# A sixteen-stage decoder on one core: the barrier between stages replaced by waits on rows and banks, and the next stage's first normalisation issued before the last residual addition

**Profiler page.** One profiled execution on the slowest core, in us unless ns is written; L12 is line 12 of the kernel. 1 busy time (PEld: TensorE's weight loads), 2 busy tenths in 40 slices (PEclk: granted clock), 3 DMA queues, 4 the chain that ended last, 5 costly groups with the idle time before them and its releaser, 6 DMA issues.

```text
span 3880.4 us, 88421 instructions
## 1 busy us (share of the span) xinstructions
PE 3013.2 (78%) x33512; PEld 2300.5 (59%) x33512; DVE 2256.3 (58%) x6293; ACT 1475.3 (38%) x2818; POOL 1253.4 (32%) x1353
## 2 busy tenths in 40 slices
PE   6886998689977986887688875966999759566592
PEld 5665776467754764665566654744767448444372
DVE  3565776668855454454477775445676454465544
ACT  2332443344432432343355542534666215202141
POOL 3553222100013353222133337143333043510445
PEclk9998998999988997999899986987999659886696
DMA  6000000000000230000100002220000113200132
GB/s 236 3 3 9 2 2 13 7 6 6 4 32 22 88 81 18 3 3 24 53 9 9 9 16 63 70 59 10 2 2 1 41 33 94 73 7 31 41 107 73
DMA packets 135416, 132.47 MB, mean 34 GB/s; under 512 B 25728, under 2 KB 113792, under 8 KB 134016
## 3 DMA queue, kind: packets, MB, share of 16 engines
q1 hardware_dynamic: 118656, 93.60, 7.6%
q0 software_dynamic: 16384, 33.59, 2.9%
HBM read 69.44 MB, written 57.67 MB: 33 GB/s over the span
## 4 chain that ended last, share of the span: by engine, by line
PE 62%; DVE 17%; ACT 9%; issue 7%; POOL 3%; DMA 1%; DVEq 0%; SPq 0%; POOLq 0%; ACTq 0%
PE banks L664 7%; ACT arena L1454 6%; DVE arena L1477 4%; PE banks L1258 4%; PE banks L1271 4%; PE banks L685 4%; PE banks L1228 3%; PE banks L1276 3%; PE banks L1738 3%; PE banks L2672 3%; PE banks L1709 3%; PE banks L1677 2%; PE banks L1700 2%; PE banks L674 2%; PE banks L1671 2%
## 5 line engine op out<-in xcount | busy, mean ns | idle before, releaser
L1477 DVE TENSOR_REDUCE arena<-banks 128x16 f32<-128x2048 f32 x128 | 289.5, 2262 | 305.3 <-PE banks L1258 305.3
L1115 POOL DMA_INDIRECT arena<-yd,arena x256 | 246.6, 963 | 321.2 <-DMA yd<-arena 247.2
L1957 POOL TENSOR_TENSOR arena<-arena 128x1024 f32<-128x1024 f32 x128 | 242.6, 1901 | 283.9 <-DVE arena L1923 283.9
L664 PE MATMUL banks<-weights,arena 128*128 x1120 | 328.2, 411 | 0.2
L1454 ACT ACTIVATE arena<-banks 128x1024 f32<-128x1024 f32 x256 | 248.2, 1021 | 182.8 <-PE banks L1276 182.8
L1487 DVE RECIPROCAL arena<-banks 128x256 f32<-128x256 f32 x128 | 223.4, 1748 | 130.9 <-PE banks L1317 70.2
L2192 POOL TENSOR_TENSOR t_var_eps<-t_meanvar,eps 128x4 f32<-128x4 f32 (+1 forms) x144 | 28.4, 197 | 818.0 <-DVE t_meanvar L2183 817.7
L774 ACT ACTIVATE arena<-banks 128x256 f32<-128x256 f32 (+2 forms) x320 | 124.0, 387 | 360.4 <-PE banks L664 357.8
L2069 POOL TENSOR_TENSOR var_eps<-meanvar,eps 128x4 f32<-128x4 f32 (+1 forms) x80 | 15.8, 197 | 703.6 <-DVE meanvar L2047 683.5
L984 DVE TENSOR_TENSOR arena<-arena,banks 128x176 f32<-128x176 f32 (+2 forms) x240 | 102.2, 426 | 223.4 <-ACT arena L774 219.1
L685 PE MATMUL banks<-weights,arena 128*128 (+2 forms) x1440 | 217.5, 279 | 2.4 <-ACT arena L786 1.7
(11 more groups left out here) (280 smaller groups left out, 7335.3 us busy)
## 6 DMA issues: line engine op xcount, KB each, us to landing
arena<-xd SPq DMA_DIRECT2D x320, 64.0 KB
yd<-arena SPq DMA_DIRECT2D x160, 128.0 KB
xd<-zeros SPq DMA_DIRECT2D x4, 4352.0 KB, 28.3
weights<-in_w_L_ffn SPq DMA_DIRECT2D x1, 4372.5 KB, 13.7
arena<-yd,arena POOLq DMA_INDIRECT x256, 2.5
weights<-in_w_L_ffn SPq DMA_DIRECT2D x1, 3076.0 KB, 11.3
xd<-x_state,arena POOLq DMA_INDIRECT x192, 2.2
weights<-in_w_L_ffn SPq DMA_DIRECT2D x1, 2980.5 KB, 10.3
```

The costliest lines, as they stand in the source:

```text
L664: ins = eng.matmul(dst, b.xt[:, k % 2, :], w[:, bass.ds(at + n * inner, inner)], start=True, stop=True)
L1115: eng.indirect_dma_start(b.g[:, at % G_RING, k, :], None, yd[0:(i // GROUPS + 1) * HALF * P, :], bass.IndirectOffsetOnAxis(b.slot_y[:, n:n ...
L1477: eng.tensor_reduce(b.max[:, n % 2, :].rearrange("p (g s) -> p g s", g=4)[:, :, 0:4], b.s[:, :, :, :], AX_X, ALU.max).then_inc(sem["s_max" ...
L1957: eng.tensor_tensor(probs, probs, bcast(b.rec[:, n % 2, hs], 2, P), ALU.mult)\
```

**Old kernel.**

- median of three runs: 3875.63 us (3863.5 to 3886.42)
- the profiled execution: 3882.2 us, of which the span from the first to the last instruction is 3880.4 us
- busy PE / DVE / ACT / POOL: 3013.2 / 2256.3 / 1475.3 / 1253.4 us
- granted TensorE clock: 0.885 of full speed over the span
- chain that ended last, by engine: PE 62%, DVE 17%, ACT 9%, issue 7%, POOL 3%, DMA 1%

**Task.**

```python
x = layernorm(x + L0_attn(x))              # window of 32, 16 heads of 8
x = ...                                    # L0: self + mlp, cross(ctx) + mlp, each with its own norms
x = layernorm(x + L0_ffn(x))               # 8 experts, 2 per row, and a shared one
x = ...                                    # L1: attention + mlp
x = layernorm(x + L1_cross(x, ctx)); x = layernorm(x + L1_ffn(x))
x = layernorm(x + L2_attn(x)); x = layernorm(x + L2_cross(x, ctx)); x = layernorm(x + L2_ffn(x))
x = layernorm(x + L3_attn(x)); x = layernorm(x + L3_cross(x, ctx)); x = layernorm(x + L3_ffn(x))
```

**Patch.**

`part_start` goes. At the start of stage l TensorE waits for the weights and for `tail_read` of the last group of stage l-1; ScalarE waits for the weights alone; VectorE waits for the weights and for all `tail_done` of its own; POOL waits for nothing. Where TensorE reads the state itself, it waits before each group's transposes for `tail_done` of the rows that it reads (`rows_done`). Where stage l normalises its input and is of the kind "heads" or "experts", VectorE and POOL do the front of its group 0 within stage l-1, before the last residual addition (`dve_early_front`, `pool_early_front`). On SP the loads of context for group 0 (in L1_cross for groups 0 and 1) come before the load of the following stage's weights, which alone still waits for all `tail_done`. The kind "narrow", which no stage of `PARTS` uses, is deleted.

```diff
-def run_tailed(eng, steps, front, body, tail):
+def run_tailed(eng, steps, front, body, following, tail):
...
     body(steps - 1, True, False)
+    following()
     tail(steps - 1)
...
-        def part_start(eng, l):
+        def weights_here(eng, l):
+            eng.wait_ge(weights_in[l % 2], 16 * (l // 2 + 1))
+
+        def results_read(eng, l):
             if l:
-                eng.wait_ge(sem["tail_done"], all_tails(l - 1))
...
+                eng.wait_ge(sem["tail_read"], afters[l - 1]["tail_read"](batch // parts[l - 1]["group"], 0))
+
+        def rows_done(eng, l, upto):
+            if l:
+                g = parts[l - 1]["group"]
+                eng.wait_ge(sem["tail_done"], afters[l - 1]["tail_done"]((upto + g - 1) // g, 0))
+
+        def early_front(l):
+            return l < len(parts) and parts[l]["kind"] in ("heads", "experts") and bool(parts[l]["norm_eps"])
+
+        def dve_early_front(eng, l):
+            if early_front(l):
+                rows_done(eng, l, parts[l]["group"])
+                dve_front_stats(eng, l, 0)
+                dve_front_norm(eng, l, 0)
+
+        def pool_early_front(eng, l):
+            if early_front(l):
+                pool_front_rstd(eng, l, 0)
...
             def transposed_x(j):
                 shared_bank()
+                rows_done(eng, l, 2 * j + 2)
...
-                for j in range(3):
+                for j in range(int(l > 0), 3):
                     dve_front_stats(eng, l, j)
                     front_norm(j)
...
+            dve_early_front(eng, l + 1)
             tail_add(groups - 1)
...
+            def spare_block(l):
+                if l:
+                    eng.wait_ge(sem["tail_done"], all_tails(l - 1))
+                if l + 1 < len(parts):
+                    load_weights(l + 1)
...
-                if l:
-                    eng.wait_ge(sem["tail_done"], all_tails(l - 1))
-
-                if l + 1 < len(parts):
-                    load_weights(l + 1)
+                if p["ctx"] != "normed":
+                    results_read(eng, l)
+                if not p["ctx"]:
+                    spare_block(l)
...
                     load_ctx(0, True)
+                    spare_block(l)
```

More of the change, by code:

```diff
@@ L1583, in mask @@
                 ins.then_inc(sem["p_mask"], 1)
-            for j in range(3):
+            for j in range(int(early_front(l) and l > 0), 3):
                 pool_front_rstd(eng, l, j)
@@ L2558, in pool_narrow @@
-        def pool_narrow(eng, l):
-            after, b = afters[l], NarrowBuffers()
-            twice = parts[l]["name"] == "L0_attn"
-            def spread_k(j, e):
-                eng.wait_ge(sem["qk_ev"], after["qk_ev"](j, e + 1))
-                for half in range(2):
-                    hs = slice(8 * half, 8 * half + 8)
-                    eng.tensor_tensor(b.kb[:, e, hs, :], bcast(b.kq[:, e, 0, :], 1, 8),
-                                      bcast(const("heads16")[:, hs], 2, P), ALU.mult)\
-                       .then_inc(sem["kb_ready"], 1)
-            def front(j):
-                pool_front_rstd(eng, l, j)
-                spread_k(j, 0)
-                spread_k(j, 1)
-            def body(i, before, more):
-                if more:
-                    pool_front_rstd(eng, l, i + 1)
-                    spread_k(i + 1, 0)
-                if before:
-                    pool_tail_rstd(eng, l, i - 1)
-                if before and twice:
-                    pool_tail_rstd(eng, l, i - 1, 1)
-                if more:
-                    spread_k(i + 1, 1)
-            def tail(i):
-                pool_tail_rstd(eng, l, i)
-                if twice:
-                    pool_tail_rstd(eng, l, i, 1)
-            run_tailed(eng, batch // 2, front, body, tail)
@@ L2878, in front, with first, following @@
                 pool_front_rstd(eng, l, j)
+            def first(j):
+                if not early_front(l):
+                    front(j)
+            def following():
+                pool_early_front(eng, l + 1)
             def tail(i):
@@ L2890, in body @@
                     front(i + 1)
-            run_tailed(eng, batch // 4, front, body, tail)
+            run_tailed(eng, batch // 4, first, body, following, tail)
         class SingleBuffers:
@@ L3026, in body, with following @@
                     dve_tail_norm(eng, l, i - 1)
-            run_tailed(eng, batch // 4, front, body, tail)
+            def following():
+                dve_early_front(eng, l + 1)
+            run_tailed(eng, batch // 4, front, body, following, tail)
         class CosineBuffers:
@@ L3158, in body, with following @@
                     dve_tail_norm(eng, l, i - 1)
-            run_tailed(eng, batch // 4, front, body, tail)
+            def following():
+                dve_early_front(eng, l + 1)
+            run_tailed(eng, batch // 4, front, body, following, tail)
         @block.tensor
         def _(eng):
+            first_start(eng)
             for l, p in enumerate(parts):
-                part_start(eng, l)
-                {"lines": pe_lines, "narrow": pe_narrow, "experts": pe_experts,
+                weights_here(eng, l)
+                results_read(eng, l)
+                {"lines": pe_lines, "experts": pe_experts,
                  "single": pe_single, "cosine": pe_cosine,
```

321 lines of the change are left out of this document (35 added, 286 removed).

**Estimate beforehand.** TensorE, busiest and most of the chain of waits, sets each boundary's cost. Savings 10.4 + 8.0 + 22.8 + 11.0 + 1.9 = 54.1 from 3882.2 give 3828.1; 6.6 below is 3821 us, own range 3803 to 3841, wider range 3785 to 3856.

**After the run.** Faster: a run takes 1.4% less time than it did.

The changed kernel takes **3816.56 us**, the median of four runs (3813.64 to 3835.26), against 3875.03 for the kernel before (four runs, 3863.5 to 3886.42): a ratio of 0.9862, 95% interval 0.9828 to 0.9897, so 1.4% faster. The forecast was 3821. The profiled execution took 3813.64, of it 3811.9 in the span.

What follows compares the result with a forecast made beforehand.

Steps and rivals of the forecast that it cites:

- L0_cross's 3.9: Boundary L0_mlp1 to L0_cross: early front and earlier context load let ScalarE start at 773.05 instead of 777.00, 3.9 us saved.
- six waits at L2106: Transposes of MLP, single and cosine stages: two of six barrier waits, behind L1_ffn and L2_ffn, only look like the barrier's.
- L1_attn's, 7.4 for 3.3: Boundary L0_ffn to L1_attn: 0.8 from the transposes and the front fitting an idle stretch of 2.50, 3.3 us saved.
- The clock into L1_cross, 1.9: Start of L1_cross: with 0.8 us of idle, the first 16 matmuls run at the upper clock level, 1.9 us saved.
- elsewhere I count nothing: Boundaries other than into L1_cross: ScalarE's evictions leave gaps behind the first transposes, so no clock gain is counted.
- L0_ffn, 6.1: Into L0_ffn TensorE moves by 6.93 less 0.8, and VectorE has room for it: 6.1 us saved.
- L3_cross, 4.0: First k projection of L3_cross: its context wait of 3.96 us goes, part of 11.0 for the two single stages.
- The waits, nothing: 56 added TensorE waits in five stages: taken as 0, with 3 us in the range; rival 1.11 each, 3884, chance 0.05.
- VectorE takes it back: Rival: VectorE, still waiting for every tail, sets starts of L1_cross, L2_attn, L0_ffn and singles; about 3846 us, chance 0.13.
- The context does not come early: Rival, single stages: SP reaches the load no sooner, 11.0 go, 3832 us; chance 0.07, shared with a clock falling back.
- More clock: Rival: L2_cross runs as L3_cross did (3809 us), and L3_cross may gain as much again (3797); chance 0.13.
- fewer gaps can only help: Argument for the clock rival, from the Trainium skill: activity releases the throttled clock, so the time would be that rival's.

Runs made afterwards that it cites:

- E1: The changed kernel without the early front, all relaxed waits kept: 3825.2 us, ratio 0.986 to the kernel before.
- E2: The changed kernel with the context of the two single stages loaded behind the next stage's weights again: 3835.73 us, ratio 0.9886 to the kernel before.
- E3: The changed kernel with TensorE again waiting for all tails of the stage before: 3838.6 us, ratio 0.9894 to the kernel before.
- profile 1: The first profile of the changed kernel, from its profiled execution of 3813.64 us.
- E4: The changed kernel with each of its 56 added row waits on TensorE written eleven times: 3821.68 us, ratio 0.9874 to the kernel before.
- E0: The changed kernel again, unedited, for a second profile: 3812.14 us, ratio 0.9838 to the kernel before.
- E5: The kernel before with only the early context loads of the two single stages, all barriers kept: 3860.58 us, ratio 0.9964 to the kernel before.
- E9: The changed kernel with ScalarE's wait for VectorE's clearing moved later in L0_self and L1_attn: 3824.98 us, ratio 0.9866 to the kernel before.
- profile 2: The second profile of the changed kernel, taken with the unedited rerun, which measured 3812.14 us.
- E8: The changed kernel with next-group statistics ahead of the last output's addition in the MLP loops, normalisation after: 3762.89 us, ratio 0.972 to the kernel before.
- E7: The changed kernel with the next group's statistics and normalisation ahead of the last output's addition in every MLP body: 3779.99 us, ratio 0.9759 to the kernel before.

**Why the prediction was right, and where it was not.**

**The starts.** Each term but the clock's is the start column, to within 0.4: the change does at each boundary what the forecast counted, 52.4 of 52.2 without the clock. E1, E2 and E3 undo a part each and the starts go back by those terms: 16.4, 11 and 22.6. With the 2.7 that L0_cross keeps in E1, that is the whole of the start column. Of L0_cross's 3.9, two thirds are the context and one third the early front (E1), as its wait of 2.62 said. One reading ahead of the sum was wrong and changes nothing in it: of the six waits at L2106 one, behind L2_ffn, only looks like the barrier's, not two; the one behind L1_ffn is at another line, L1664.

**The first tails: the sum agrees, its terms do not.** From the forecast to the first tails of profile 1 the terms miss by up to 4.6, in all by 13.0 one way and 12.7 the other. That these cancel to 54.5 is luck. The largest surplus is L1_attn's, 7.4 for 3.3, and it is the clock's: E2 and E4 start this stage just as early, but their first tails gain only 3.5 and 3.6, at a granted clock of 0.80 instead of 0.86. The stretch from the last but one tail of L0_ffn to the first of L1_attn, in the changed kernel and in E4 (columns as in E0):

```profile
1470.50:1533.50 63.00, 40.95 (x759) 32.44 (x761) 29.12 (x82) 20.02 (x40) 14.22 (x20) 0.86 0.04 11
```

```profile
1462.70:1529.40 66.70, 44.84 (x759) 34.73 (x761) 29.09 (x81) 20.02 (x40) 14.22 (x20) 0.80 0.03 10
```

There is luck in the time too. The forecast set the new median 6.6 below its sum, as the median before lies below its profile; but profile 1 is the fastest of its four runs, 2.9 below their median. So the two profiles differ by 68.6 and the medians by 58.5.

**The clock into L1_cross, 1.9: wrong.** The 16 matmuls did come to the upper level, 3.78 to 2.02. The 16 behind them gained 0.6 as well (2.58 to 1.95). But I stopped counting there, and the clock fell at the value projections, between whose groups TensorE is idle for 0.73: four groups at 2.04 to 2.05 instead of 1.10, 0.95 each from start to start, and 32 matmuls at 3.78 instead of 2.06 give back 5.5, where the profile of before had drawn the upper level. Against E3 and E5, which drew the lower level one group later, the loss is one group's. The other missed side of the same step is "elsewhere I count nothing": into L0_mlp1 the up projections gained 1.6.

**L0_ffn, 6.1: right at the start, 3.5 to 4.0 at the first tail.** POOL's first scatter came 6.5 earlier (20.8 to 14.3 behind the last but one tail), the first expert's transposes 4.1 (71.0 to 67.0). VectorE's first ranking copy (L830) came only 3.3 earlier, all the idle time that it had ahead of it, the second 5.7, and those from the third on 3.5 to 4.1: the room that the forecast saw in the first group did not carry through the eight groups. What took it back there is not shown.

**L3_cross, 4.0: 3.7 at the start, 1.1 at the first tail**, and so in seven of the eight profiles of kernels with this start and no added matmuls (E9 has 3.2): the second group's projection now runs at the lower level, 2.08, where in the kernel before it had the upper one, 1.12.

```profile
3463.51 2.08 PE L2620 MATMUL banks<-z_t,weights 128*128 128x512 f32 x2 [1.80 <-ACT z_t L2171]
```

```profile
3525.40 1.12 PE L2915 MATMUL banks<-z_t,weights 128*128 128x512 f32 x2 [1.84 <-ACT z_t L2121]
```

**The waits, nothing:** right (E4). **VectorE takes it back:** wrong (E3). **The context does not come early:** wrong (E2, E5).

**More clock.** In the first pair of profiles the loops gave 14.6: 15.8 from L2_cross and 6.7 from L3_cross, as that rival said, and some 12 lost in the loops of L0_mlp1 and L1_mlp. In profile 2 L2_cross gave 3.2 and all loops together 2.9. So it is a draw, and 3816.56 lies between the forecast's 3821 and this rival's 3809. The reading that fewer gaps can only help fails in this trace: after 0.88 of idle instead of 6.20 the projections and scores behind ran at the lower level, one group earlier than in E3 and E5. That page of the Trainium skill ("TensorE: Matmul & The Clock Gate", Part 1) also says that the warm-up at the start of a kernel varies between its runs; the two profiles of L2_cross differ likewise, but in a loop deep in the kernel.

**What to carry to other kernels.**

Price a relaxed barrier by the first instruction of the engine that the new stage waits for, boundary by boundary: these terms came out to 0.4, and eleven of thirteen repeated to 0.05. What follows the start is the clock's as well, and only several profiles show which part. Then look for the same order inside the loops: the early front, worth 16 in the starts of six boundaries, was worth about 50 in the bodies of three loops (E8), once POOL's part lay beside the addition; about half of these were falls of the clock that no longer came. Where a loop of equal instructions has two body times in one profile, its clock is at stake, and no single profile prices it.

**What the runs showed of the hardware.**

A body of the single stages takes 10.3 at a granted clock of 0.88 to 1.00 and 13.5 at 0.63 to 0.72. With the same instructions L2_cross kept to the first for four bodies in one profile and to the second for five in the next (E0); in E7 the two take turns. The length of TensorE's idle time does not tell them apart: the longest stretch in such a body is about 1.8 in the slow ones (3003.80 above) and 2.22 in the fast ones:

```profile
3038.98 1.13 PE L2620 MATMUL banks<-z_t,weights 128*128 128x512 f32 x2 [2.22 <-ACT z_t L2171]
```

Two matmuls of no use per group in these stages made the kernel 14 to 18 us faster. In the MLP loops, with idle times of 2.84 and 3.66 in each body (the changed kernel), the clock fell in all three; with 1.39 to 1.55 (E8's L0_mlp1 and L1_mlp) it did not, and with 2.21 (E8's L0_mlp2) in one body. Over a hundred satisfied waits more in a loop of 324.1 left it at 324.0.
